# A separate side stream for the graph layer in a four-block transformer kernel, a semaphore per lane for x, and a redrawn table of instruction order

### What does this kernel compute?

```python
x = L0(x, cond)          # adaptive norm, 16-head attention (head size 64), then norm + MLP (512, GELU)
x = L1(x, cond, adj)     # graph layer: edge biases from adj, 16 heads over 20 neighbours, two directions
x = L2(x, cond)          # norm, 16-head attention (head size 8), then norm
x = L3(x, cond)          # adaptive norm, causal 16-head attention (head size 8), then norm + MLP (512, GELU)

# L1, in short
self_feat = concat(x, cond) @ W_self.T + b_self
for d in range(2):
    aff = (q[d] @ k[d].T) / sqrt(8)                      # 256 x 16 heads x 20 neighbours
    w = softmax(where(adj_any[d], aff, NEG) + edge_bias[d])
    out += (w @ self_feat[:20]) per head @ Wout[d] + bout[d]
x = x + relu(self_feat + out)
```

### Which lines change?

The light stream of each engine is split: `layer1` (and `edges` on VectorE) becomes a stream K, the rest stays L. `x_ready` becomes two semaphores: `x1_ready` counts the updates by `layer1`, `x_ready` all others. Two waits are new. ScalarE's `mlp` waits until the graph layers planned before it have read `vbd` (it shares its memory with the MLP's `ff`), and VectorE's `layer1` waits for the MLP before it. `ORDER` is new for all engines, with the landings of the DMA copies taken from a trace.

```diff
-def lights(phases):
+def lane(phases):
...
+X_UPDATES_BY_LANE = [[p for p in X_UPDATES if (p in SIDE) == side] for side in range(2)]
...
 def x_before(phase):
 
     earlier = [p for p in ENDED_ORDER[:ENDED_ORDER.index(phase)] if p in X_UPDATES and p[-1] == phase[-1]]
-    return X_UPDATES.index(earlier[-1]) + 1 if earlier else 0
+    return earlier[-1] if earlier else None
 
 
 def x_after(*phase):
-    return X_UPDATES.index(phase) + 1
+    return X_UPDATES_BY_LANE[phase in SIDE].index(phase) + 1
+
+
+def ended_before(name, phase):
+
+    return [p for p in ENDED_ORDER[:ENDED_ORDER.index(phase)] if p[0] == name]
...
+        def wait_x(eng, phase):
+
+            eng.wait_ge((x_ready, x1_ready)[phase in SIDE], x_after(*phase))
...
                 def mlp(layer, b):
                     yield
                     nc.scalar.preload_act_table_set(GELU_SET)
+                    if ended_before("layer1", ("mlp", layer, b)):
+                        act.wait_ge(y1_sum, NT * len(ended_before("layer1", ("mlp", layer, b))))
...
+                    wait_x(dve, ended_before("mlp", ("layer1", b))[-1])
...
                             nc.vector.scalar_tensor_tensor(out=xT[:, b], in0=sfb[:], scalar=0.0, in1=xT[:, b],
-                                                           op0=ALU.max, op1=ALU.add).then_inc(x_ready, 1)
+                                                           op0=ALU.max, op1=ALU.add).then_inc(x1_ready, 1)
...
                 merge("PE", dict(S=into_s_banks(), T=into_st_banks(), P=into_o_banks(),
-                                 L=lights({"late mods": late_mods} | dict(
-                                     norm=norm, project=project, mlp=mlp, layer1=layer1, qkv=qkv))))
+                                 L=lane({"late mods": late_mods} | dict(norm=norm, project=project, mlp=mlp, qkv=qkv)),
+                                 K=lane(dict(layer1=layer1))))
...
 ORDER = dict(
     PE=(
-        "2L 4S 6L 2S 2L 9S 6L 2S 2L 3S T S 6L T S 2L 2P S T S 6L 2P 2L S L T S 2P T S 2P 2L T 3S 2P S T 2P 2S T 2S 2P S L "
...
+        "2L 3S 6L 3S 2L 11S 6L 3S 2L T S T 2P S 6L 2P S T 2L S T 2P S 6L 2P S T 3L S T 2P 3S 2L S T 2S 2P 2S T S 2P S L "
+        "2S 2P 2S T S L 2S 2L T S 2P 6L S 2P T S 3L T S 5L S 2P K S T 3K S 2P 2K 2S 2L 2K S K T S 2P S 2K 2S 2K S 2K T S "
```

More of the change, by code:

```diff
@@ L280 @@
     PE=(
[12 rows of a table removed]
[13 rows of a table added]
     ),
     ACT=(
[9 rows of a table removed]
[9 rows of a table added]
     ),
     DVE=(
[10 rows of a table removed]
[10 rows of a table added]
     ),
     POOL=(
[3 rows of a table removed]
+        "28L 18A 8L 10A 15K A K A 5K A K A 5K 2A 8L 2A 8L 2A 2Z 7A 9L A 26K A K A 5K 4Z 4L 2Z 8L 6A Z A Z 3A 15K A 3K A "
+        "9K 2A 3K 9L 2K A M Z A 5Z 4L 2M 13L 3M 15K 8L 12K M 5K M 8L 2M 13L M 8L 2M 13L M 8L 2M 9L 2M 12L 3M 13L 2M 13L "
+        "3M 8L 5M 8L M 12L 5K "
     ),
@@ L586, in cond_seq_kernel @@
         x_ready = sem("x_ready")
+        x1_ready = sem("x1_ready")
         ff_ready = sem("ff_ready")
@@ L752, in _ @@
                 for b in range(B):
-                    sp.wait_ge(x_ready, x_after("mlp", 3, b))
+                    wait_x(sp, ("mlp", 3, b))
                     sp.dma_start(out_t[b], xT[:, b, :]).then_inc(out_stored, 16)
@@ L864, in norm @@
                     gb = {"0a": GB0A, "0b": GB0B, "2a": GB2, "2b": SH2, "3a": GB3A, "3b": GB3B}[name]
-                    updates = x_before(("norm", name, b))
-                    if updates:
-                        pool.wait_ge(x_ready, updates)
+                    update = x_before(("norm", name, b))
+                    if update:
+                        wait_x(pool, update)
                     else:
@@ L925, in _ @@
                 merge("POOL", dict(A=pair_sums(), M=spreads(), Z=stack_rooms(),
-                                   L=lights(dict(norm=norm, layer1=layer1, qkv=qkv))))
+                                   L=lane(dict(norm=norm, qkv=qkv)), K=lane(dict(layer1=layer1))))
             @block.scalar
@@ L1096, in _ @@
                 merge("ACT", dict(E=exps(), M=shift_rows(), R=reciprocals(), G=first_values(),
-                                  L=lights(dict(norm=norm, mlp=mlp, layer1=layer1, qkv=qkv))))
+                                  L=lane(dict(norm=norm, mlp=mlp, qkv=qkv)), K=lane(dict(layer1=layer1))))
             @block.vector
@@ L1460, in _ @@
                 merge("DVE", dict(X=maxima(), O=outputs(), G=first_values(),
-                                  L=lights({"late mods": late_mods} | dict(
-                                      norm=norm, project=project, mlp=mlp, edges=edges, layer1=layer1, qkv=qkv))))
+                                  L=lane({"late mods": late_mods} | dict(norm=norm, project=project, mlp=mlp, qkv=qkv)),
+                                  K=lane(dict(edges=edges, layer1=layer1))))
             @block.tensor
@@ L1492, in norm @@
                     if x_before(("norm", name, b)):
-                        pe.wait_ge(x_ready, x_before(("norm", name, b)))
+                        wait_x(pe, x_before(("norm", name, b)))
                     else:
@@ L1778, in w1 @@
                         return w1s[:, at:at + D]
-                    pe.wait_ge(x_ready, x_after("mlp", 0, b))
+                    wait_x(pe, ("mlp", 0, b))
                     wait_free(pe, ("nz", b))
```

### Where does the old version spend its time?

One profiled execution on the slowest core, in us unless ns is written; L12 is line 12 of the kernel. 1 busy time (PEld: TensorE's weight loads), 2 busy tenths in 40 slices (PEclk: granted clock), 3 DMA queues, 4 the chain that ended last, 5 costly groups with the idle time before them and its releaser, 6 DMA issues. The chain is left out here.

```text
span 444.0 us, 9426 instructions
## 1 busy us (share of the span) xinstructions
PE 397.1 (89%) x3196; PEld 261.2 (59%) x3196; DVE 304.2 (69%) x846; ACT 277.7 (63%) x596; POOL 176.3 (40%) x226
## 2 busy tenths in 40 slices
PE   5999898999999999999998898885859599999975
PEld 5645565566755667565565464552527477787653
DVE  4677999559455684547868589873949588876731
ACT  2455564656557665476558856772638376978774
POOL 7712232129232488324885228330313313321300
PEclk9999999999999999999999999996979989999998
DMA  5880340000000021100112300013130313420000
GB/s 153 316 120 2 41 54 0 2 0 1 1 2 0 1 64 35 47 2 8 50 33 68 105 27 2 1 42 102 35 104 18 104 35 101 117 77 12 3 13 12
DMA packets 35007, 21.25 MB, mean 48 GB/s; under 512 B 22928, under 2 KB 31504, under 8 KB 34704
## 3 DMA queue, kind: packets, MB, share of 16 engines
q1 hardware_dynamic: 34960, 20.65, 17.8%
HBM read 16.97 MB, written 3.67 MB: 46 GB/s over the span
## 5 line engine op out<-in xcount | busy, mean ns | idle before, releaser
L1005 ACT ACTIVATE pt<-psum 128x512 f32<-128x512 f32 (+1 forms) x192 | 103.1, 560 | 74.2 <-PE psum L1644 24.4
L1213 DVE TENSOR_REDUCE negm<-psum 128x2 f32<-128x512 f32 x128 | 84.2, 684 | 20.0 <-PE psum L1570 10.2
L782 POOL TENSOR_TENSOR pairsum<-pt 128x256 f32<-128x256 f32 x64 | 47.0, 738 | 97.2 <-ACT pt L1005 96.8
L794 POOL COPY big<-mT 32x1024 bf16<-32x1024 bf16 x32 | 33.2, 1038 | 105.0 <-ACT mT L992 104.1
L1618 PE MATMUL psum<-big 128*128 128x256 bf16 (+1 forms) x256 | 46.9, 265 | 3.4 <-ACT pt L1005 2.7
L1210 DVE TENSOR_REDUCE negm<-psum 128x3 f32<-128x384 f32 x64 | 34.4, 553 | 10.2 <-PE psum L1557 9.6
L1639 PE MATMUL psum<-big 64*128 64x256 f32 x256 | 39.2, 398 | 2.3 <-ACT pt L1005 2.2
L1260 DVE TENSOR_TENSOR oT<-psum,rden 128x256 f32<-128x256 f32 x64 | 26.7, 418 | 19.4 <-ACT rden L1025 18.9
L1686 PE MATMUL psum<-pt,room 128*64 128x256 f32 x256 | 34.7, 392 | 0.2
L1686 PE MATMUL psum<-pt,vpad 128*32 128x256 f32 (+1 forms) x512 | 33.1, 379 | 1.9 <-ACT pt L1005 1.8
L1555 PE MATMUL psum<-big 72*128 72x128 bf16 (+1 forms) x128 | 24.9, 255 | 10.9 <-DMA big<-scratch 10.6
(11 more groups left out here) (183 smaller groups left out, 856.6 us busy)
## 6 DMA issues: line engine op xcount, KB each, us to landing
big<-scratch SPq DMA_DIRECT2D x96, 96.0 KB
scratch<-room SPq DMA_DIRECT2D x48, 64.0 KB, 2.0
adj_s<-adj SPq DMA_DIRECT2D x16, 110.0 KB, 3.9
w0s<-w SPq DMA_DIRECT2D x1, 1536.0 KB, 7.6
w3s<-w SPq DMA_DIRECT2D x1, 1088.0 KB, 10.6
room<-wqk SPq DMA_DIRECT2D x8, 128.0 KB, 3.3
xT<-x_t SPq DMA_DIRECT2D x4, 128.0 KB, 2.2
w1s<-w SPq DMA_DIRECT2D x1, 512.0 KB, 8.5
```

The source lines that it names most:

```text
L782: nc.gpsimd.tensor_tensor(pairsum[:, u % SUM_RING, :], pt[:, pt_slot(u), 0:T], pt[:, pt_slot(u), T:2 * T], ALU.add).then_inc(pairsum_ready, 1)
L794: nc.gpsimd.tensor_copy(stacks[SHIFT_ROW:128, b % ROOMS, 0, GH * g:GH * (g + 1), :], mT[SHIFT_ROW:128, at % 2, :].unsqueeze(1).broadcast_t ...
L1005: nc.scalar.activation(pt[:, pt_slot(u), 0:width], psum[:, ST_BANK + u % 2, 0:width], ACT.Exp, scale=EXP_SCALE[layer]).then_inc(pt_ready, 1)
L1213: ins = nc.vector.tensor_reduce(negm[:, g, 0:NT, j], bk.rearrange("p (q k) -> p q k", q=NT), AX_X, ALU.max, negate=True)
```

### How fast was the old version?

| what | value |
|---|---|
| time, median of three | 449.86 us |
| profiled execution | 445.71 us, span 444.0 us |
| TensorE (PE) busy | 397.1 us, 89% |
| VectorE (DVE) busy | 304.2 us, 69% |
| ScalarE (ACT) busy | 277.7 us, 63% |
| GpSimd (POOL) busy | 176.3 us, 40% |
| granted TensorE clock, mean | 0.977 |

### What was predicted before the run?

TensorE, busy 397.1 of 444.0 us, was taken as the bound, so only idle time (47 us) could be won. About half of 16 us of waits plus some clock, 9 us, gave 441 us, range 430 to 454 us.

### What happened to the run time?

Change in run time: -3.2%.

The kernel took 435.15 us with the change (median of four executions, 432.9 to 438.38), against 449.38 us before (median of four). The ratio is 0.9681, with a 95% interval of 0.9621 to 0.974. The profiled execution took 433.96 us, with a span of 432.2 us: 11.8 us less than the 444.0 us before.

A forecast was written before the change was run, and what follows sets the result against it.

The forecast's parts named there:

- a score placed before its landing holds up all behind it: TensorE, 300 to 360 us: in-order scores placed before their stacks land block later work; a table with traced landings avoids this.
- the landings cost 16 us of waits and 2 to 4 us of clock: TensorE, 300 to 360 us: stack waits of 10.6 and 5.2 us, plus an estimated 2 to 4 us from clock dips.
- its own stream ends the graph layer some 10 us earlier: Last graph layer, x updated at 283.8 us: if a separate stream ends it some 10 us earlier, the first stall goes.
- half of the 16 us of waits and some of the clock are won, 9 us: 300 to 360 us: about half the waits and some clock won, 9 us, as little other work fills late waits.
- the path to the other side that the prediction named: Block 0 attention delayed by early graph-layer steps, two or three new 5 us stalls: 458 us; chance of over 1% slower 0.22.

### Why was the prediction right, and where it was off?

The forecast was 441 us in a range of 430 to 454; 435.15 us was measured. Its direction and its main mechanism were right, one of its reasons was wrong, and terms of its sum were mis-sized, in opposite directions.

**The main cause.** The gain comes from the order of the instructions behind 292 us. That is the moment at which the last batch of block 2 begins its copies: q and k are stored to DRAM and loaded back as stacks, for which the scores wait. The old order put the scores of the next batch in front while their stack was still being copied, and TensorE stood still four times, 15.8 us in all, mostly in waits of 5 us. The new order has other work there, and these waits are gone. With the old order up to 292 us and the new one behind it, the changed kernel took 434.22 us, ratio 0.9603. The reverse took 458.94 us, with 19.0 us of such waits. With the stacks filled from another input, so that no score waited for these copies, the old order fell to 423.73 us and the new one stayed at 434.17.

**That a score placed before its landing holds up all behind it, and that the new table puts other work ahead: right.** The Trainium skill says the same of the engine: in "PSUM — Partial Sum Buffer", section "Engine vs sequencer instructions", matmuls start and complete in program order. The trace agrees: TensorE stood from 299.6 to 304.8 us before the scores, and work that stood behind them ran without a wait right after, from 305.63 us.

**That the landings cost 16 us of waits and 2 to 4 us of clock: too small.** On one chip the kernel before took 447.37 us, and 423.73 us in the same order without these landings, so they cost 23.6 us. Two things add to the waits. The first is a knock-on delay: behind each waiting score stood the norm and the projection that feed the next copies, and the stores for the next three batches came 6.3, 14.7 and 14.1 us later than with the new order. The second is the clock, which fell behind each of the three long waits. Four matmuls of the same shape (L1618) took 0.60 us at 296.64 us, before the wait of 5.21 us, and 1.06 us right after it, where the granted clock was 0.50 (306 to 309 us), the lower of its two levels. Over the stretch from 291.9 to 310 us the granted clock was 0.81, and 1.00 in the same order without the landings. Between those two kernels the span differs by 22.6 us: 14.5 us of idle time (46.9 against 32.4) and 8.1 us of busy time (397.1 against 389.0). The Trainium skill, "TensorE: Matmul & The Clock Gate", section "What's actually happening", knows two states of TensorE's clock, 1.2 and 2.4 GHz, and says that "the default state is throttled, and activity releases the throttle." The pair of 0.60 and 1.06 us agrees with it in kind; its factor is 1.8.

**That its own stream ends the graph layer some 10 us earlier, and that the first wait goes by this: wrong.** Its last update of x came at 285.3 us after 283.8 before, and the copies began at 291.83 after 292.12. With the new streams and semaphores but the old order, the kernel took 450.55 us, ratio 0.9985 (0.9944 to 1.0025). The first wait went mainly because the scores of that batch stand later, not because the copies came earlier. The Trainium skill's "Perfetto Trace Analysis", section "Optimization Strategy", advises to find the gaps and then make their dependencies "start sooner, or complete faster." Little of either happened for the first landing: its last loads were issued 1.6 us earlier, where the wait was 5.21 us. The gap was filled with work that did not depend on it.

**That half of the 16 us of waits and some of the clock are won, 9 us: mis-sized.** The reason given was that near the end there is little other work to fill a wait with. All 15.8 us of waits went. What was given back came from elsewhere, and in the sum this stood at nothing: other idle time of TensorE grew from 31.1 us (46.9 less 15.8) to 37.1 us, and the mean granted clock went from 0.977 to 0.972. So the clock won behind 292 us was lost at other places. In times, on one chip: the landings cost 23.6 us, the new order costs 10.4 us where there are no landings to hide (434.17 against 423.73 us), and the difference of 13.2 us is near the 14.2 us measured for the change. The forecast put the first too small and the second at nothing, so that 441 us lies near 435.15 us is in part luck.

The largest single wait among the losses is early in the kernel. VectorE's waits from 11 to 60 us begin with

```profile
DVE room L1342 <- DMA adj_s<-adj: 5.8, 1, 5.8
```

The new order lets VectorE take the graph layer's edges before their adjacency has landed, and the copies of the values for block 0's attention stand behind them. TensorE then waits 4.4 us for VectorE, until 30.6 us. The granted clock from 22 to 44 us is 0.80 and 0.73 (11 us each). This is the path to the other side that the prediction named, an early graph layer that holds up block 0. It occurred, but once. (The 458 us that it gave for this path is less than its own two or three stalls of 5 us would make: 460 to 465 us.) At 44 us TensorE had done 170 matmuls instead of 226; most of that was made up by 255 us (1688 against 1709). A second loss stands from 270 to 281 us, while the graph layer's last batch runs: 53 matmuls instead of 83, at a granted clock of 0.70 instead of 1.00, behind small waits of at most 1.5 us. At 291.9 us the new order was 36 matmuls behind. What this first part costs does not show in the times: 434.22 us with the old one and 435.15 us with the new one, with overlapping intervals.

**What stays open.** Not every link was moved alone. Moving only the waiting scores behind the work that was ready shrank the waits from 15.8 to 11.7 us in the fastest execution, and the median, 446.45 us, is not told apart from the kernel before. The trace shows block 3's norm still behind the scores there, 5 us later than in the order that wins. That this norm is what is missing, and with it that the knock-on delay runs through this chain, is read from the rows and was not tested by itself. Whether the late order wins as much without the new streams and semaphores was not tried. In the two kernels whose stacks are filled from another input, the scores are of other data; that the new order ran at the same clock of 0.972 with either data speaks against an effect of the data.

### What carries over to other kernels?

On an engine that works in program order, look at what stands behind an instruction that waits for a DMA: if that includes a step that feeds the next DMA, a late landing can delay the next round as well (here 6.3 us, then 14.7 us, then no more), and the slower clock comes on top. To see what a landing really costs, take the copies out of the chain and time the kernel; here 15.8 us of waits were worth 23.6 us. And when a table of order is redrawn, time its halves apart: here the second half alone won all of the gain (434.22 us), and the first half alone won nothing (458.94 us).

### What did the runs show that was not expected?

The cost of the landings in the old order is 23.6 us (423.73 us without them, against 447.37 us for the kernel before on the same chip). That is one and a half times the 15.8 us of waits that the profile lists. A third of the 22.6 us by which the spans differ is busy time, which no list of waits shows; the mean granted clock was 0.977 with the landings and 0.996 without.

The order that hides the landings is 10.4 us slower than the old order once there is nothing to hide (434.17 against 423.73 us). Part of this lag arises before the late landings: at 291.9 us TensorE had done 1955 matmuls in the new order and 2002 in the old one. From there to 370 us the new order lost another 38 (747 against 785), at a clock of 1.00 in both. So an order drawn around a latency can keep a price when the latency is gone.
